# First cross attention: keys and values of a tile projected side by side, three tiles ahead

### What does this kernel compute?

```python
q = x @ Wq.T
kv = concat([context @ Wk.T, context @ Wv.T], -1).reshape(b, m, 32, 16, 2)
k, v = kv[..., 0], kv[..., 1]
q, k = rmsnorm(q), rmsnorm(k)
out = softmax(q @ k.T * 16 ** -0.5) @ v      # per head; x = x + out
```

### What was edited?

Keys and values of a tile are projected together, in 12 products of 512 columns in place of 24 of 256, three tiles ahead. The two PSUM banks that held keys and values apart now alternate by tile. `vals` has four slots. ScalarE takes the keys of tile n+3 between the exponentials 1 and 2, and the values of tile n+3 after exponential 3. The semaphores `k_projected` and `v_projected` become `kv_projected`.

```diff
-        vals = sb("vals", [P, 2, HH, XHD + 1], F32)
+        vals = sb("vals", [P, SLOTS, HH, XHD + 1], F32)
...
-        acc, s_bank, kv_bank, spare_bank = g.bank[0:2], g.bank[2:6], g.bank[6], g.bank[7]
-        k_part, v_part = kv_bank[:, 0:HW], spare_bank[:, HW:2 * HW]
+        acc, s_bank, kv_bank = g.bank[0:2], g.bank[2:6], g.bank[6:8]
...
+                def project(n, s, half):
                     pe.wait_ge(ctx_split, n + 1)
                     for c in range(NC):
                         if isinstance(n, int) and n == 0:
                             pe.wait_ge(w_split, c + 1)
-                        last = project(s, c, out, half * D)
-                    last.then_inc(k_projected, 1)
+                        last = product3(pe, kv_bank[s % 2], [b[:, s, c * P:(c + 1) * P] for b in (ctx_hi, ctx_lo)],
+                                        [b[:, c, half * D:(half + 1) * D] for b in (w_hi, w_lo)], c == 0, c == NC - 1)
+                    last.then_inc(kv_projected, 1)
...
-                keys(0, 0, 0, k_part)
-                keys(1, 1, 0, spare_bank[:, 0:HW])
-                values(0, 0, spare_bank[:, HW:2 * HW])
+                project(0, 0, 0)
+                project(1, 1, 0)
                 pe.wait_ge(k_copied, 1)
-                keys(2, 2, 0, k_part)
+                pe.wait_ge(vals_ready, 1)
+                project(2, 2, 0)
...
                     if at + 3 < STEPS:
-                        pe.wait_ge(k_copied, n + 3)
+                        pe.wait_ge(k_copied, n + 2)
+                        pe.wait_ge(vals_ready, n + 2)
                         if at + 3 == MT:
                             pe.wait_ge(w_split, 2 * NC)
-                        keys(n + 3, (s + 3) % SLOTS, half_of(at + 3), k_part)
-                    pe.wait_ge(vals_ready, n + 1)
-                    if at + 1 < STEPS:
-                        values((s + 1) % SLOTS, half_of(at + 1), v_part, range(NC))
+                        project(n + 3, (s + 3) % SLOTS, half_of(at + 3))
+                    else:
+                        pe.wait_ge(vals_ready, n + 1)
...
-                        take_keys(n + 3, (s + 3) % SLOTS, k_part)
+                        take_keys(n + 3, (s + 3) % SLOTS)
                     exps(2)
                     exps(3)
-                    if at + 1 < STEPS:
+                    if at + 3 < STEPS:
                         act.wait_ge(pv_done, 4 * n + HG)
-                        take_values(n + 1, s + 1, v_part)
+                        take_values((s + 3) % SLOTS)
...
                     if at + 4 < STEPS:
-                        dve.wait_ge(v_projected, n + 1)
+                        dve.wait_ge(kv_projected, n + 1)
                         split_ctx(n + 4, s)
```

More of the change, by code:

```diff
@@ L292, in stage_cross0 @@
                              "w_rounded", "w_split"))
-        (ctx_hi_ready, ctx_split, consts_ready, k_projected, v_projected, k_squared, k_copied, k_step, k_scaled,
+        (ctx_hi_ready, ctx_split, consts_ready, kv_projected, k_squared, k_copied, k_step, k_scaled,
          k_stacked, vals_ready, scores_ready, probs_ready, pv_done, acc_taken) = (
              sem(n) for n in (
-                 "ctx_hi_ready", "ctx_split", "consts_ready", "k_projected", "v_projected", "k_squared", "k_copied",
+                 "ctx_hi_ready", "ctx_split", "consts_ready", "kv_projected", "k_squared", "k_copied",
                  "k_step", "k_scaled", "k_stacked", "vals_ready", "scores_ready",
@@ L403, in weigh @@
                         last = pe.matmul(acc[grp // 2][32 * q:32 * q + XHD + 1, (grp % 2) * L:(grp % 2 + 1) * L],
-                                         vals[:, s % 2, 4 * grp + q, :], probs[s % 2][:, grp, at:at + L],
+                                         vals[:, s, 4 * grp + q, :], probs[s % 2][:, grp, at:at + L],
                                          start=False, stop=False, skip_group_check=True)
@@ L469, in round_w, with take_keys, take_values @@
                     act.activation(w_hi[:, c, cols], w_raw[:, c, cols], ACT.Copy).then_inc(w_rounded, 1)
-                def take_keys(n, s, src):
-                    act.wait_ge(k_projected, n + 1)
+                def take_keys(n, s):
+                    src = kv_bank[s % 2][:, 0:HW]
+                    act.wait_ge(kv_projected, n + 1)
                     act.activation(sq[:, s % 2, :], src, ACT.Square).then_inc(k_squared, 1)
                     act.activation(k_raw[:, s, :], src, ACT.Copy).then_inc(k_copied, 1)
-                def take_values(n, s, src):
-                    act.wait_ge(v_projected, n + 1)
-                    act.activation(vals[:, s % 2, :, 0:XHD], heads_of(src, XHD), ACT.Copy).then_inc(vals_ready, 1)
+                def take_values(s):
+                    act.activation(vals[:, s, :, 0:XHD], heads_of(kv_bank[s % 2][:, HW:2 * HW], XHD),
+                                   ACT.Copy).then_inc(vals_ready, 1)
                 act.sem_inc(probs_ready, 2)
@@ L485, in _ @@
                     act.activation(q_sq[:, t, :], s_bank[t], ACT.Square).then_inc(q_squared, 1)
[L486 to L489, removed]
+                for n in range(2):
+                    take_keys(n, n)
+                    take_values(n)
                 for c in range(NC):
@@ L496, in _ @@
                 act.wait_ge(k_step, 1)
-                take_keys(2, 2, k_part)
+                take_keys(2, 2)
+                take_values(2)
                 def body(n, s, at):
```

### What did one profiled run look like?

One profiled execution on the slowest core, in us unless ns is written; L12 is line 12 of the kernel. 1 busy time (PEld: TensorE's weight loads), 2 busy tenths in 40 slices (PEclk: granted clock), 3 DMA queues, 4 the chain that ended last, 5 costly groups with the idle time before them and its releaser, 6 DMA issues. The chain is left out here.

```text
span 1475.5 us, 31922 instructions
## 1 busy us (share of the span) xinstructions
PE 1377.7 (93%) x11752; PEld 1074.6 (73%) x11758; DVE 1004.8 (68%) x1664; ACT 788.4 (53%) x1149; POOL 83.5 (6%) x73
## 2 busy tenths in 40 slices
PE   6999999999979889999989999978999688899998
PEld 4677776777746479999977777755666455899997
DVE  7666677666657467767547877877999634676664
ACT  3677777777744455545432232227888213555552
POOL 0000000000012300000011111110000100000000
PEclk8999999999989979999999999988999788999999
DMA  5343443443233077656115233218887121576661
GB/s 168 71 90 88 124 116 80 89 92 90 50 98 131 0 253 260 207 205 203 59 39 191 104 124 114 86 67 177 173 174 154 47 52 65 200 240 216 215 207 73
DMA packets 133710, 191.42 MB, mean 130 GB/s; under 512 B 75002, under 2 KB 96604, under 8 KB 130445
## 3 DMA queue, kind: packets, MB, share of 16 engines
q1 hardware_dynamic: 133645, 190.53, 44.4%
HBM read 154.34 MB, written 17.48 MB: 116 GB/s over the span
## 5 line engine op out<-in xcount | busy, mean ns | idle before, releaser
L187 PE MATMUL psum<-m_x_hi,m_gu_hi 128*128 128x256 f32 x780 | 223.3, 286 | 1.7 <-DVE m_h L2476 1.4
L188 PE MATMUL psum<-m_x_hi,m_gu_lo 128*128 128x256 f32 x780 | 222.7, 286 | 0.0
L189 PE MATMUL psum<-m_x_lo,m_gu_hi 128*128 128x256 f32 x780 | 222.7, 285 | 0.0
L1601 DVE TENSOR_REDUCE x_peaks<-psum 128x2048 f32 (+1 forms) x64 | 146.3, 2290 | 50.6 <-PE psum L1479 50.6
L187 PEld LDWEIGHTS psum<-m_x_hi,m_gu_hi 128*128 128x128 f32 x780 | 151.2, 194 | 5.4 <-issue 1.9
L187 PE MATMUL psum<-x_w_hi,x_ctx_hi 128*128 128x256 f32 x512 | 152.9, 299 | 0.0
L188 PEld LDWEIGHTS psum<-m_x_hi,m_gu_lo 128*128 128x128 f32 x780 | 151.1, 194 | 1.5
L189 PEld LDWEIGHTS psum<-m_x_lo,m_gu_hi 128*128 128x128 f32 x780 | 151.0, 194 | 0.0
L504 ACT ACTIVATE x_probs<-psum 128x1024 f32<-128x1024 f32 x128 | 124.1, 1022 | 47.4 <-PE psum L394 47.4
L504 ACT ACTIVATE x_w_raw<-psum 128x1024 f32<-128x1024 f32 x128 | 124.2, 1025 | 40.9 <-PE psum L394 37.3
L188 PE MATMUL psum<-x_w_hi,x_ctx_lo 128*128 128x256 f32 x512 | 145.6, 284 | 0.0
(11 more groups left out here) (340 smaller groups left out, 2838.1 us busy)
## 6 DMA issues: line engine op xcount, KB each, us to landing
m_gu_raw<-in_m_gu SPq DMA_DIRECT2D x41, 768.0 KB, 4.3
e_w<-x_keys_dram SPq DMA_DIRECT2D x45, 512.0 KB, 6.8
m_gu_raw<-in_m_gu SPq DMA_DIRECT2D x18, 1024.0 KB, 4.9
x_ctx_raw<-in_ctxT SPq DMA_DIRECT2D x64, 256.0 KB, 2.8
m_dn_raw<-in_m_down SPq DMA_DIRECT2D x16, 768.0 KB, 4.3
m_dn_raw<-in_m_down SPq DMA_DIRECT2D x18, 512.0 KB, 5.1
x_keys_dram<-x_keys_hi SPq DMA_DIRECT2D x16, 512.0 KB, 3.2
x_keys_dram<-e_wqp SPq DMA_DIRECT2D x16, 512.0 KB, 2.6
```

The source lines that it names most:

```text
L187: pe.matmul(out, a[0], b[0], start=start, stop=False, skip_group_check=True)
L188: pe.matmul(out, a[1], b[0], start=False, stop=False, skip_group_check=True)
L189: return pe.matmul(out, a[0], b[1], start=False, stop=stop, skip_group_check=True)
L1601: dve.tensor_reduce(peaks[:, t, 4 * m:4 * m + 4, bass.ds(k, 1)].rearrange("p h k -> p (h k)"), g.psum[:, at:at + BANKS, :], AX, ALU.max).t ...
```

### How fast was the old version?

| | |
|---|---|
| median time | 1479.64 us |
| span of the profiled execution | 1475.5 us |
| first cross attention's steps | about 36 to 424 us of the span |
| 90 to 200 us: busy PE / VectorE / ScalarE | 110.0 / 70.5 / 86.1 us, granted clock 1.00 |
| 300 to 400 us: busy PE / VectorE / ScalarE | 100.0 / 65.7 / 78.7 us, granted clock 1.00 |
| 512 products L187, 256 columns, projection | 152.9 us busy, mean 299 ns |
| 128 exponentials L504 | 248.3 us busy, mean about 1023 ns |

### What was predicted before the run?

TensorE barely bounds the 6.0 us steps; its saving of some 6 us is taken back by the two-step loop. Steps 0 to +2 us and last steps -2 us give 1479 us, no change, range 1467 to 1492 us.

### Faster or slower?

Run time stayed within half a per cent, up by 0.29%.

The kernel after takes 1482.12 us (median of 20 runs, 1479.25 to 1486.47) against 1477.78 us for the kernel before (20 runs, 1473.36 to 1483.27). The ratio is 1.0029, with a 95% interval of 1.0018 to 1.0041: slower by about 4.3 us, small but clear of the noise.

A forecast was written before the change was run, and what follows sets the result against it.

The forecast's parts named there:

- The mechanism that it named: Stage's steps: keys done only with values, square about 3.0 us after projection's start, not 1.80; two-step loop binds.
- The loop's length: Square through normalization, transposing DMA, scores and projection to square: 10.9 us before, 12.05 after, binding at 6.0 us a step.
- What TensorE gives: Projection in the stage's steps: 12 wide products take 2.75 us against 2.85 for 24 narrow, some 6 us over 64 steps.
- The last steps: End of the stage: a 2.0 us wait of ScalarE for late values goes away, -2 us.
- The strongest way to the other side: Wide products at pure streaming pace, more loop slack: steps 5.75 us, kernel about 1463 us; faster by over 1%: 0.13.

### Why was the prediction wrong?

The prediction was no change, 1479 us; the kernel became slower by 0.29%, about 4.3 us. The time lay inside the range. The mechanism that it named is the main cause of the outcome, and what missed was the size of terms, each of which missed towards the faster side.

- **The main cause.** In the kernel before, keys and values were projected apart, and ScalarE squared the keys while TensorE went on with values. Side by side, a tile's keys are done only with its values, so the square comes about 3.05 us after the projection's start in place of 1.80 us. The square begins a loop that spans two steps: normalization and stacking on VectorE, transposing DMA, scores two steps later, the next projection. It had slack (10.9 us in 12.0 us) and now binds, at 12.22 us for two steps: the repeated steps of the stage took 355.2 us in place of 350.3. Run for run: with narrow products and separate signals the ratio to the kernel before was 1.0005, and with one wait moved, so that the keys are taken only after the values, 1.0088. With three small operations taken out of the normalization in the kernel after, two steps fell from 12.22 to 11.85 us and the repeated steps from 355.20 to 346.25 us; the same cut in the kernel before left its repeated steps at 350.5 us. (The whole kernel before became about 4 us faster by that cut, for reasons outside those steps that are in part open; so the repeated steps show the loop, and the whole times alone would not.)
- **The loop's length was mis-sized.** This is the step that failed. The prediction summed the loop to 5.35 + 3.1 + 0.6 + 3.0 = 12.05 us against the old period of 12.0 us, and booked 0 to 2 us for the steps. The common turn in the trace after is 5.43 + 3.17 + 0.55 + 3.07 = 12.22 us. The term most at fault is the first, from the square to the issue of the transposing DMA: it was read from one step, 24 us ahead of the last square of the stage, where it is 5.35 us, and it is 5.43 us in 20 of 29 turns, in the kernel before too. The DMA's landing up to the start of the scores was 3.17 us in place of 3.1, and the projection up to the square 3.07 in place of 3.0. None is off by a tenth, but the forecast hung on the difference to 12.0 us, 0.05 us forecast and 0.22 us measured. Those 20 turns make 4.4 of the 4.9 us that the repeated steps lost; the turns with the shorter first term lose less (12.10 us in one near the end).
- **What TensorE gives: right for the projection, a quarter to a half of it lost in the steps.** The prediction had 0.1 us a step, 6 us in all, from 24 products 0.119 us apart against 12 that are 0.229 us apart. (It counted 21 intervals between 385.11 and 387.60 us; there are 20, the first of 0.22 us, and the other 19 are 0.1195 us each, so the pace stands.) From the first product of a projection to the scores behind it the trace before has 3.06 us and the trace after 2.94. With the keys taken only after the values in both kernels, two steps took 12.32 us with narrow products and 12.22 with wide ones, 0.05 us a step; with the loop cut short in both kernels, so that it has slack, 12.00 us in the kernel before and 11.85 in the kernel after, 0.075 us a step. The Trainium skill says in "Perfetto Trace Analysis", section Matmuls: "Larger matmuls are more efficient than smaller matmuls, when possible." These runs agree by those 0.10 and 0.15 us in two steps, and the joint signal that came with the width cost 0.32. The Trainium skill's page "TensorE: Matmul & The Clock Gate", section Back-to-back issue gap, gives N / 2.4 + 2.5 ns as the isolated gap at full clock, and about 131 ns for products of 512 columns in a sustained stream; worked out from the first, as an estimate, 24 products of 256 columns and 12 of 512 differ by 0.03 us. The traces have 0.1195 and 0.229 us as the paces of streams of such products here, so a difference of 0.1 us, and the measurement decides.
- **The last steps: misread.** The prediction booked 2 us of gain for "late values", from a wait of 2.0 us of ScalarE. The trace before puts TensorE's wait at that point (1.74 us ahead of the scores at 414.98 us) down to the transposing DMA of the keys, thus to the same loop; the kernel after still has 1.37 us of it, at 420.84 us. A wait of ScalarE for TensorE says nothing of what TensorE waited for. With the shift of 1.25 us in a square's place taken off, the end of the stage gained some 0.5 us. The first two lines are of the kernel before, the third of the kernel after:

```profile
414.98 0.61 PE L394 MATMUL psum<-x_q_rows,x_keysT 64*128 64x256 f16 x8 [1.74 <-DMA x_keysT<-x_k_stack]
415.41 1.94 ACT L504 ACTIVATE x_probs<-psum 128x1024 f32<-128x1024 f32 x2 [2.03 <-PE psum L394]
...
420.84 0.61 PE L383 MATMUL psum<-x_q_rows,x_keysT 64*128 64x256 f16 x8 [1.37 <-DMA x_keysT<-x_k_stack]
```

- **The start: left out.** To the square of tile 5 the kernel after needs 2.7 us more, of which some 1.4 us are not that shift. The prediction had no term for it, and no run isolated it. (That square came between 51.6 and 57.3 us in the six executions, at granted clocks of 0.94 to 0.99 from 36 to 90 us.)
- **The strongest way to the other side** was steps of 5.75 us, from wide products at a pure streaming pace. The pace was 0.229 us, as in the later stage, and even with the loop's length cut, steps took 5.92 us.
- **A misreading without effect:** ScalarE's idle time in a step of the kernel before was put at 0.9 us; its waits there are 0.18 and 1.12 us.

### What carries over to other kernels?

When two products are merged into one wider one, look first at what waited for the earlier half, and follow its loop around all engines and DMAs until it closes, over as many steps as it spans. An engine that is busy all the time can have a loop right behind it with a tenth of slack, and a signal given 1.25 us later can then cost more than the issue time saved. Where a sum of four durations is compared with a period and the two agree to half a per cent, each hundredth counts in every turn: take every term as the median over many turns, not from one step (here 5.43 us against 5.35), and up to the start of the work that waits, not only up to the landing. Slower is then the likelier side, though that is an argument and not a result: a loop that has become the longest passes on no time that is saved outside it, and each delay within it counts in full.

### What was not expected of the hardware?

At a granted clock of 1.00 (2.4 GHz) from 90 to 400 us in both kernels, products of 256 columns start 0.1195 us apart and products of 512 columns 0.229 us. The second 256 columns of a wide product thus cost some 0.110 us and the first 0.1195: of the width, only some 10 ns for each pair of narrow products are to be had, though the mean durations in the profile (299 and 284 ns against 421 and 394 ns) suggest some 175 ns for a pair. From the first product of a projection to the scores behind it the two traces have 3.06 us (the line below, of the kernel before, and the projection that starts at 385.11 us) and 2.94 us (397.44 to 400.38 us in the kernel after):

```profile
388.17 0.61 PE L394 MATMUL psum<-x_q_rows,x_keysT 64*128 64x256 f16 x8
```

The way from VectorE's last work on a tile to the issue of its transposing DMA has two lengths in the traces, 0.18 to 0.19 us in the 20 turns with the longer first term and 0.10 to 0.12 us in the other nine, in the kernels before and after alike. In a loop that binds, this counts in every turn. What sets it was not tested.
